# Storing the rows of each adjacency tile in another order in memory

### What is the reference?

```python
h = relu(layernorm(x))
a = (adj == 1)                                   # 8192 x 8192
x = x + (a @ h / a.sum(1)) @ W0.T + b0           # layer 0: mean over neighbours
h = relu(layernorm(x))
wh = h @ W1
e = leaky_relu(wh @ a1 + (wh @ a2).T, 0.2)       # layer 1: attention
e = where(adj > 0, e, -9e15)
x = x + elu(softmax(e, axis=-1) @ wh)
```

### Which lines change?

The host stores the rows of each tile in another order, and the load reads them back in the old order: partition 8e + k gets the row at place 16k + e (e from 0 to 15, k from 0 to 7). What arrives in `adj_in` is the same as before. Rows of neighbouring partitions inside a group of eight lie 16 rows, 128 KB, apart in the source; partitions eight apart read adjacent rows.

```diff
+ROWS_EACH = 8
...
                 if g < STEPS - 1:
-                    sp.dma_start(adj_in[:, g % ADJ_RING], adj[g]).then_inc(adj_loaded[g % ADJ_RING], 16)
+                    sp.dma_start(adj_in[:, g % ADJ_RING], adj[g].rearrange("(k e) f -> e k f", k=ROWS_EACH)).then_inc(adj_loaded[g % ADJ_RING], 16)
                 else:
                     for half, loaded in enumerate([adj_loaded[g % ADJ_RING], last_loaded]):
                         part = slice(half * HALF_TILE, (half + 1) * HALF_TILE)
-                        sp.dma_start(adj_in[:, g % ADJ_RING, part], adj[g][:, part]).then_inc(loaded, 16)
+                        sp.dma_start(adj_in[:, g % ADJ_RING, part], adj[g][:, part].rearrange("(k e) f -> e k f", k=ROWS_EACH)).then_inc(loaded, 16)
...
-                        "in_adj": ordered.reshape(BLOCKS * BLOCKS, P, tj * blk), **shared})
+                        "in_adj": np.ascontiguousarray(ordered.reshape(BLOCKS * BLOCKS, P // ROWS_EACH, ROWS_EACH, tj * blk).transpose(
+                            0, 2, 1, 3)).reshape(BLOCKS * BLOCKS, P, tj * blk), **shared})
```

### What did one profiled run look like?

One profiled execution on the slowest core, in us unless ns is written; L12 is line 12 of the kernel. 1 busy time (PEld: TensorE's weight loads), 2 busy tenths in 40 slices (PEclk: granted clock), 3 DMA queues, 4 the chain that ended last, 5 costly groups with the idle time before them and its releaser, 6 DMA issues.

```text
span 837.3 us, 13454 instructions; the slowest of 8 cores (829.6 to 837.3 us)
## 1 busy us (share of the span) xinstructions
PE 657.3 (79%) x5374; PEld 547.3 (65%) x5374; DVE 549.6 (66%) x1113; ACT 208.0 (25%) x439; POOL 25.4 (3%) x28
## 2 busy tenths in 40 slices
PE   3897657667789798888888878687886878878896
PEld 2786545445568687676767767565675757766685
DVE  6866538577676667656675766656556577657667
ACT  5682118668420201001020010201001020112222
POOL 0000000000000000000000000000000000100000
PEclk9999998999989999998999999999899999999998
DMA  8999999999999999999999999999999999999990
GB/s 269 337 345 341 332 335 341 342 339 323 342 343 346 328 339 341 340 333 336 336 342 341 339 335 341 342 336 340 327 345 331 343 341 329 330 344 340 338 303 34
DMA packets 38366, 274.35 MB, mean 328 GB/s; under 512 B 4256, under 2 KB 4640, under 8 KB 5280
## 3 DMA queue, kind: packets, MB, share of 16 engines
q1 hardware_dynamic: 38304, 273.50, 96.7%
HBM read 272.96 MB, written 0.52 MB: 327 GB/s over the span
## 4 chain that ended last, share of the span: by engine, by line
DMA 81%; DVE 11%; PE 3%; ACT 2%; issue 1%; SPq 1%; DVEq 0%; ACTq 0%
DMA adj_in<-in_adj 81%; DVE eq L647 7%; PE agg_ps L877 2%; DVE xs L678 2%; ACT gt L402 1%; DVE stats L684 1%; PE strip_ps L908 0%; SPq L330 0%; PE strip_ps L851 0%; SPq L315 0%; PE side_ps L859 0%; PE strip_ps L859 0%; DVE mean_var L687 0%; DVE scale_deg L674 0%; ACT y L439 0%
## 5 line engine op out<-in xcount | busy, mean ns | idle before, releaser
L877 PE MATMUL agg_ps<-h,eq 128*128 128x257 f16 x4096 | 519.4, 282 | 154.5 <-DVE eq L647 149.0
L877 PEld LDWEIGHTS agg_ps<-h,eq 128*128 128x128 f16 x4096 | 400.3, 101 | 259.5 <-DVE eq L647 186.5
L647 DVE TENSOR_SCALAR eq<-adj_in 128x2048 f16<-128x2048 int32 (+1 forms) x258 | 314.9, 1221 | 246.2 <-DMA adj_in<-in_adj 243.3
L908 PE MATMUL strip_ps<-y,prob 128*128 128x129 f32 x1024 | 126.3, 277 | 2.3 <-DVE prob L753 2.3
L908 PEld LDWEIGHTS strip_ps<-y,prob 128*128 128x128 f32 x1024 | 120.8, 194 | 3.6 <-issue 1.8
L413 ACT ACTIVATE agg_raw<-agg_ps 128x257 f32<-128x257 f32 x63 | 23.6, 386 | 367.3 <-PE agg_ps L877 365.9
L753 DVE SCALAR_TENSOR_TENSOR prob<-r_row,g_col,mask 128x1024 f32<-128x1024 f32 (+1 forms) x66 | 82.5, 1252 | 2.2
L402 ACT ACTIVATE gt<-adj_in,cst 128x2048 uint8<-128x2048 int32 x32 | 63.3, 1997 | 47.1 <-DMA adj_in<-in_adj 47.1
L358 POOL TENSOR_TENSOR xs<-xs,par_s 128x512 f32<-128x512 f32 x16 | 20.2, 1262 | 688.7 <-DVE xs L678 628.9
L427 ACT ACTIVATE log_var<-mean_var,cst 128x4 f32<-128x4 f32 (+2 forms) x22 | 6.5, 296 | 127.9 <-DVE mean_var L687 127.9
L678 DVE SCALAR_TENSOR_TENSOR xs<-agg_raw,scale_deg,xs 128x128 f32<-128x128 f32 x126 | 36.8, 348 | 1.5
(11 more groups left out here) (91 smaller groups left out, 173.9 us busy)
## 6 DMA issues: line engine op xcount, KB each, us to landing
adj_in<-in_adj SPq DMA_DIRECT2D x255, 1024.0 KB, 17.4
xs<-in_x SPq DMA_DIRECT2D x3, 1024.0 KB, 18.7
xs<-in_x SPq DMA_DIRECT2D x2, 512.0 KB, 5.9
adj_in<-in_adj SPq DMA_DIRECT2D x2, 512.0 KB, 12.7
out_rows<-adj_in SPq DMA_DIRECT2D x2, 192.0 KB, 2.0
par_s<-in_par SPq DMA_DIRECT2D x1, 320.0 KB, 6.2
out_rows<-adj_in SPq DMA_DIRECT2D x1, 128.0 KB, 1.8
```

Of the source, the lines that this page charges most:

```text
L647: nc.vector.tensor_scalar(eq[:, g % EQ_RING, part], adj_in[:, g % ADJ_RING, part], 1.0, None, ALU.is_equal).then_inc(eq_made, 1)
L877: mm = nc.tensor.matmul(agg_ps[:, bank_of(p, i), 0:HW], eq[:, g % EQ_RING, k * width + i * P:k * width + (i + 1) * P], h[:, s * columns + ...
L908: mm = nc.tensor.matmul(strip_out(i), prob[:, n % PROB_RING, i * P:(i + 1) * P], y[:, y_of(n), :], start=(n == 0 and i % PER_BANK == 0), s ...
```

### What were the times without the change?

| what | value |
|---|---|
| median of 3 runs | 839.94 us |
| profiled execution: its own time | 839.07 us |
| its span on the slowest core | 837.3 us |
| spans of the 8 cores | 829.6 to 837.3 us |
| mean granted TensorE clock of the cores | 0.962 to 0.977 |
| DVE busy / ACT busy | 549.6 / 208.0 us |
| HBM read | 272.96 MB, 327 GB/s over the span with the writes |

### What did the forecast say?

The prediction took the adjacency stream to bound the kernel: 837.3 x 0.967 = 810 us of stream at 338 GB/s, plus 27 us of start and tail. It predicted 840 us, range 831 to 857.

### Faster or slower?

Slower: a run takes 31.2% more time than it did.

| | before | after |
|---|---|---|
| median | 839.94 us (5 runs, 839.42 to 841.43) | 1110.94 us (5 runs, 1095.25 to 1119.90) |
| ratio | 1 | 1.312, 95% interval 1.307 to 1.316 |
| profiled span, slowest core | 837.3 us | 1107.9 us |
| spans of the 8 cores | 829.6 to 837.3 us | 1016.6 to 1107.9 us |
| mean granted TensorE clock of the cores | 0.962 to 0.977 | 0.897 to 0.928 |

The kernel became 31% slower. The ratio and its interval compare only runs in which no half of the chip was slowed, and these are two of the five after the change, 1095.25 and 1109.73 us. The page of the slowest core after the change: the engines' busy times, the DMA share and the rate in 40 slices, the packets, the queue, the chain of waits by line, and the loads.

A forecast was written before the change was run, and what follows sets the result against it.

The forecast's parts named there:

- The adjacency stream sets the time: Loads of adj_in: their queue moves 273.50 MB, keeps the sixteen DMA engines at 96.7% of the span; PE waits for data.
- Time changes only if the rate at which 8 KB rows are read changes: Adjacency loads wait only for ring slots, freed as fast as tiles land; each 1% of rate is worth 8 us.
- the 27 us that the prediction kept outside the stream: Start and tail of the kernel, 27 us beside 810 us of stream, claimed not to move.
- The split of its source, sixteen groups of eight, should suit the sixteen engines as before: Adjacency load: each engine assumed to serve eight neighbouring partitions, reading eight rows 128 KB apart instead of 64 KB in one piece.
- The rate now varies only from 336 to 339, so I expect it to stay: Adjacency stream: 338 GB/s expected to stay, given 336 to 339 over stretches of 150 and 200 us; within 0.2%: chance 0.43.
- The issue of one transfer may take longer, which is hidden: Issue of three-dimensional adjacency loads: any extra time hidden, as a transfer lands in 17.4 us with up to six in flight.
- The way to slower that it named: Memory reads: an engine's rows share one memory part; rate 329 GB/s, stream 831 us, time 861 us; slower by over 0.2%: 0.30.

### Why was the prediction wrong?

**The main cause.** The load's source pattern changed from 128 rows to 16 x 8 rows, and in that form a packet takes a DMA engine about a third longer (458 ns in the mean against 338). The memory order by itself has no part that can be seen. With the old order of the rows kept but read as 16 groups of 8 (with an unused row between the groups, so that they stay apart) the kernel took 1129.15 us against 841.18. With three dimensions but 128 outermost (each row cut into two halves 512 KB apart) it took 851.74 us against 837.23. The change itself took 1110.94 us against 839.94. That it is the outermost 16 and not the split of the partitions' rows as such is likely and not shown: no kernel had another split, but one that loaded each tile in eight plain loads of 16 rows, with no split, kept the DMA engines full at 237 GB/s and took 1156.54 us.

**"The adjacency stream sets the time": right.** The queue that carries the adjacency tiles kept the DMA engines busy for 96.7% of the span before and 99.0% after, and its loads are 91% of the chain of waits after.

**"Time changes only if the rate at which 8 KB rows are read changes": right.** Packets (38304) and bytes (273.50 MB) stayed; the mean engine time of one packet rose from 338 to 458 ns, so the stream rose from 810 to 1097 us, by 287 us, and the span rose by 271 us. The rest fits the 27 us that the prediction kept outside the stream: they shrank to 11.

**"The split of its source, sixteen groups of eight, should suit the sixteen engines as before": the step that failed.** The prediction assumed that each engine serves the same eight neighbouring partitions before and after, counted the engines and asked only about the memory; a cost of the load's form it put at nothing, with no measured case of such a form. That term measured 287 us. The number of engines did stay, as the DMA share of 1.01 at only 238 GB/s shows. The Trainium skill, "DMA: Bandwidth & Descriptors", section "Why a DMA increments its semaphore by 16 and not by 1", has it as the largest number up to 16 that divides the slowest dimension of both sides, which is 16 in both kernels; the trace agrees. But sixteen busy engines are not sixteen engines at full speed. The rate went from 338 GB/s to 273.50 MB / 1097 us = 249 GB/s.

**"The rate now varies only from 336 to 339, so I expect it to stay": no argument.** The steadiness of a stream in one form says nothing of another form. After the change the rate wanders from 224 to 317 GB/s in slices of 28 us.

**The way to slower that it named, rows 128 KB apart falling on the same part of the memory, at 861 us: wrong in mechanism and in size.** With 136 KB between the rows of a group of eight the kernel took 1107.99 us, with 256 KB 1118.99 us. This way also stood outside the prediction's own range, which ended at 857 us. The Trainium skill has a rule of that kind, "DMA: Bandwidth & Descriptors", section "Latency and other measured facts", on row pitches of large powers of two, measured in copies from memory to memory from 512 KB up, where a few KB of padding bring the rate back; at 128 KB the 8 KB of padding brought nothing back, so this isn't a case of it.

**"The issue of one transfer may take longer, which is hidden": right.** SyncE waited 912 us for free slots of the ring after the change.

**What stays open** is why the 16 x 8 form makes rows slow. The likeliest account, argued and not shown, is that it changes which partitions each engine writes. The Trainium skill, same page, section "The descriptor swizzle", gives a plain transfer to 128 partitions a split in which each engine writes four partitions and the four that lie 32 further, so that by its map each has a port of the memory on the chip to itself. If in the 16 x 8 form each engine writes eight neighbouring partitions instead, two engines share a port in turn by that map. No view here tells which engine moved a packet.

Three things lean that way. The typical row of 8 KB went from a median of 309 ns to one of 518 ns, with 99% under 640 ns, near twice 309, as if two engines shared one path. The rate wanders with the same work, as if engines fell in and out of step. And when every tile was loaded in eight plain loads of 16 rows, to every eighth partition, the median row took 445 ns, although the engines were busy for only 69.9% of the time and the source was one piece: neither a full queue nor a split source is needed for slow rows.

Against it stand sizes. When the tile was loaded in three parts of the slow form, the kernel whose first load covered partitions 32 to 95 took 1134.67 us, and the one whose first load covered 0 to 63 took 1182.31, each in a single run. By the port map, with engines in step, the former should have taken at most 1000 us; and the 4.0% between them is hardly more than the 3.9% between two runs of one kernel (the one with 256 KB between the rows). With eight loads of 16 neighbouring partitions, where four engines would meet at a port, the kernel took 1156.54 us, and the account wanted at least 1300. The kernel that wrote every eighth partition took 1359.22 us, but its time was set by issuing. That the source side or the making of the loads is the cause remains possible.

### What carries over to other kernels?

Keep the 128 partitions as the outermost dimension of both sides of a load into the memory on the chip, and put an extra dimension inside it: here 128 x 2 x 1024 cost 1.7%, and 16 x 8 x 2048 cost 31%. Where a host writes the data anyway, let it write the order that a plain two-dimensional load reads. And when a load's form changes, compare the rate at a full DMA share: "the engines are busy and the bytes are the same" doesn't show that it runs at the same speed. A prediction that rests on a new form of load should give that form a price or a chance of its own.

### What did the runs show of the hardware?

- A load of 1 MB into 128 partitions ran at 336 to 339 GB/s for each core with 128 rows as the outermost dimension, and at 231 to 281 GB/s in stretches of 150 and 200 us with 16 x 8 rows, at a full DMA share in both.
- For rows of 8 KB, five memory orders (64 KB in one piece with groups 72 or 128 KB apart, single rows 128, 136 or 256 KB apart) gave 1099 to 1129 us in one load form. How far apart they lie made no difference beyond the scatter (two runs of one kernel took 1097.80 and 1140.17 us).
- Pieces of 4 KB instead of 8 KB, the two of a partition 512 KB apart, cost little: 330 to 331 against 336 to 339 GB/s.
- Loads of 16 strided partitions were slow to issue: 2056 of them made SyncE's queue 90% of a chain of 1357.4 us, about 0.6 us for each, with the DMA engines 69.9% busy; with 16 neighbouring partitions the engines were full. The median 8 KB row took 445 ns in the first and 513 ns in the second, against 309 ns with plain loads of 128 rows.
- The slow form also scatters: the cores' spans lay between 829.6 and 837.3 us before and between 1016.6 and 1107.9 us after.
